# A graph layer with two layer norms: in the dense stage, 1/tot on VectorE through PSUM, x added on GpSimd, one root for both variances

### What does this kernel compute?

```python
agg = segment_sum(msg, src)            # 100000 x 48
tot = segment_sum(mj, src)             # 100000
agg = agg / clip(tot, 1e-8)[:, None]
y = h + agg                            # h is x
mu = mean(y, axis=-1); var = mean(square(y - mu), axis=-1)
g = (y - mu) / sqrt(var + 1e-5) * gamma + beta
out = layernorm(x + g)                 # the same norm, without gamma and beta
```

### What does the change do?

VectorE now makes the product with 1/tot (1/tot is written to PSUM, `p_rt`, for two slices at once on every second turn), and GpSimd adds x. The multiplication by 1/deviation is on all 17 rows on GpSimd; the one by gamma is on 12 rows on GpSimd and 5 on VectorE, which reads gamma from PSUM (`p_gam`). The squares of slice n-2 and of slice n-5 lie side by side, so that one sum, one root and one reciprocal of 34 columns serve both variances. ScalarE scales 12 output rows and not 14, VectorE 5. The PSUM ring of z has 3 places and not 4. The pipeline's loop is unrolled over 12 turns and not 4, with 10 turns ahead of it and not 6.

```diff
@@ -58,8 +58,8 @@
 CA = 10
 TRING = 4
 NST = XJ // CJ
-TPEEL = 6
-assert (NST - TPEEL) % TRING == 0
+TPEEL = 10
+assert (NST - TPEEL) % 12 == 0
 ARENA = 14744
 BK = 65
 assert NST * CJ == XJ
@@ -74,8 +74,10 @@
 SET_VTS = 39
 SET_TOTAL = 45
 TRAIL = 7
-OA, OB, OC = 7, 11, 14
-UA = 15
+OA, OC = 8, 12
+GA = 12
+ZRING = 3
+UNROLL = 12
 SPLIT = ((0, CA), (CA, CJ))
 LAST = 6
 
@@ -174,11 +176,11 @@
         edge_end = at[0]
 
         at[0] = 0
-        agg_t = [carve3(CJ, S) for _ in range(TRING)]
+        agg_all = carve3(TRING * CJ, S)
+        agg_t = [agg_all[:, q * CJ:(q + 1) * CJ, :] for q in range(TRING)]
         y_t = [carve3(CJ, H) for _ in range(TRING)]
         z_t = [carve3(CJ, H) for _ in range(TRING)]
-        sq1 = carve3(CJ, H)
-        sq2 = carve3(CJ, H)
+        sq = carve3(2 * CJ, H)
 
         gam = sb("gam", [P, 1, H], F32)
         bet = sb("bet", [P, 1, H], F32)
@@ -188,12 +190,10 @@
         mean_w = sb("mean_w", [P, P], F32)
         ones = sb("ones", [BK, P], BF16)
         bet_k = sb("bet_k", [BK, 1, H], BF16)
-        rm = sb("rm", [P, CJ, 1], F32)
-        rt = [sb(f"rt{n}", [P, CJ, 1], F32) for n in range(2)]
-        ss = [sb(f"ss{n}", [P, CJ, 1], F32) for n in range(2)]
-        sd = [sb(f"sd{n}", [P, CJ, 1], F32) for n in range(2)]
-        rs1 = [sb(f"rs1_{n}", [P, CJ, 1], F32) for n in range(2)]
-        rs2 = [sb(f"rs2_{n}", [P, CJ, 1], F32) for n in range(TRING)]
+        rm = sb("rm", [P, 2 * CJ, 1], F32)
+        ss = sb("ss", [P, 2 * CJ, 1], F32)
+        sd = sb("sd", [P, 2 * CJ, 1], F32)
+        rs = [sb(f"rs{n}", [P, 2 * CJ, 1], F32) for n in range(2)]
         bet_part = sb("bet_part", [P, 1, H], BF16)
         vsum = [sb(f"vsum{n}", [P, CJ, 1], F32) for n in range(2)]
 
@@ -204,6 +204,8 @@
         p_agg = ps[2][:, 0, :]
         p_look = [ps[3][:, n, :] for n in range(2)]
         p_z = ps
+        p_gam = ps[ZRING][:, 0, 64:64 + H].rearrange("p (j k) -> p j k", j=1)
+        p_rt = [ps[ZRING][:, n, 0:2 * CJ].rearrange("p (j k) -> p j k", k=1) for n in range(2)]
 
 
         s_w = sem("s_w")
@@ -254,9 +256,10 @@
 
         s_agg = [sem(f"s_agg{q}") for q in range(TRING)]
         s_out = [sem(f"s_out{q}") for q in range(TRING)]
-        s_rm, s_rt, s_t, s_y, s_q1, s_s1, s_d1, s_r1, s_u, s_v, s_vs, s_pv, s_z, s_q2, s_s2, s_d2, s_r2, s_o, s_op, s_ud = (
-            sem(n) for n in ("s_rm", "s_rt", "s_t", "s_y", "s_q1", "s_s1", "s_d1", "s_r1", "s_u", "s_v", "s_vs",
-                             "s_pv", "s_z", "s_q2", "s_s2", "s_d2", "s_r2", "s_o", "s_op", "s_ud"))
+        s_rm, s_rt, s_t, s_y, s_q1, s_q2, s_ss, s_sd, s_rs, s_u, s_v, s_vs, s_pv, s_z, s_o, s_op = (
+            sem(n) for n in ("s_rm", "s_rt", "s_t", "s_y", "s_q1", "s_q2", "s_ss", "s_sd", "s_rs", "s_u", "s_v", "s_vs",
+                             "s_pv", "s_z", "s_o", "s_op"))
+        s_gam, s_vd = sem("s_gam"), sem("s_vd")
 
         block = ctx.enter_context(nc.Block())
 
@@ -278,9 +281,9 @@
 
             for n in range(TPEEL):
                 body(n, n, lambda lag, n=n: n >= lag)
-            with eng.Fori(0, (NST - TPEEL) // TRING) as i:
-                for k in range(TRING):
-                    body(i * TRING + (TPEEL + k), TPEEL + k, lambda lag: True)
+            with eng.Fori(0, (NST - TPEEL) // UNROLL) as i:
+                for k in range(UNROLL):
+                    body(i * UNROLL + (TPEEL + k), TPEEL + k, lambda lag: True)
             for n in range(NST, NST + LAST):
                 body(n, n, lambda lag, n=n: n - lag < NST)
 
@@ -451,21 +454,17 @@
                 if on(3):
                     k, q = n - 3, (f - 3) % TRING
                     pool.wait_ge(s_u, k + 1)
-                    pool.wait_ge(s_ud, k + 1)
-                    nc.gpsimd.tensor_tensor(y_t[q], y_t[q], gam[:, :, :].broadcast_to([P, CJ, H]), ALU.mult).then_inc(s_v, 1)
+                    nc.gpsimd.tensor_tensor(y_t[q][:, 0:GA, :], y_t[q][:, 0:GA, :], gam[:, :, :].broadcast_to([P, GA, H]),
+                                            ALU.mult).then_inc(s_v, 1)
+                if on(1):
+                    k, q = n - 1, (f - 1) % TRING
+                    pool.wait_ge(s_t, k + 1)
+                    nc.gpsimd.tensor_tensor(y_t[q], y_t[q], xc[:, bass.ds(k * CJ, CJ), :], ALU.add).then_inc(s_y, 1)
                 if on(2):
-                    k, q, h = n - 2, (f - 2) % TRING, (f - 2) % 2
-                    pool.wait_ge(s_r1, k + 1)
-                    nc.gpsimd.tensor_tensor(y_t[q][:, 0:UA, :], y_t[q][:, 0:UA, :], rs1[h][:, 0:UA, :].broadcast_to([P, UA, H]),
+                    k, q = n - 2, (f - 2) % TRING
+                    pool.wait_ge(s_rs, n - 1)
+                    nc.gpsimd.tensor_tensor(y_t[q], y_t[q], rs[f % 2][:, 0:CJ, :].broadcast_to([P, CJ, H]),
                                             ALU.mult).then_inc(s_u, 1)
-                if on(0):
-                    q = f % TRING
-                    pool.wait_ge(s_rt, n + 1)
-                    if f >= TRING:
-                        pool.wait_ge(s_vs, n - (TRING - 1))
-                        pool.wait_ge(s_pv, n - (TRING - 1))
-                    nc.gpsimd.tensor_tensor(y_t[q], agg_t[q][:, :, 0:H], rt[f % 2][:, :, :].broadcast_to([P, CJ, H]),
-                                            ALU.mult).then_inc(s_t, 1)
 
             turns(pool, turn_t)
 
@@ -555,48 +554,38 @@
             evacuate(NCH - 1, NCH - 1)
 
 
-            def scaled(k, f, a, b):
+            def scaled(f, h, a, b):
 
                 q = f % TRING
                 for j in range(a, b):
-                    last = nc.scalar.activation(z_t[q][:, j, :], row_z(q, j, j + 1)[:, 0, :], ACT.Copy, scale=rs2[q][:, j, :])
+                    last = nc.scalar.activation(z_t[q][:, j, :], row_z(f % ZRING, j, j + 1)[:, 0, :], ACT.Copy,
+                                                scale=rs[h][:, CJ + j, :])
                 return last
 
             def turn_t(n, f, on):
                 if on(6):
-                    act.wait_ge(s_r2, n - 5)
-                    scaled(n - 6, f - 6, 0, OA)
-                if on(2):
-                    k = n - 2
-                    act.wait_ge(s_s1, k + 1)
+                    act.wait_ge(s_rs, n - 2)
+                    act.wait_ge(s_out[(f - 6) % TRING], nth(n - 6, f - 6, TRING, 16))
+                    act.wait_ge(s_op, n - 5)
+                    scaled(f - 6, (f - 1) % 2, 0, OA)
+                if on(2) or on(5):
+                    a, b = 0 if on(2) else CJ, 2 * CJ if on(5) else CJ
+                    act.wait_ge(s_ss, n - 1)
                     if f >= 3:
-                        act.wait_ge(s_r1, k)
-                    nc.scalar.activation(sd[0][:, :, :], ss[0][:, :, :], ACT.Sqrt, scale=1.0 / H, bias=eps[:, :]).then_inc(s_d1, 1)
+                        act.wait_ge(s_rs, n - 2)
+                    nc.scalar.activation(sd[:, a:b, :], ss[:, a:b, :], ACT.Sqrt, scale=1.0 / H, bias=eps[:, :]).then_inc(s_sd, 1)
                 if on(6):
-                    act.wait_ge(s_op, n - 5)
-                    scaled(n - 6, f - 6, OA, OB)
-                if on(5):
-                    k = n - 5
-                    act.wait_ge(s_s2, k + 1)
-                    if f >= 6:
-                        act.wait_ge(s_r2, k)
-                    nc.scalar.activation(sd[1][:, :, :], ss[1][:, :, :], ACT.Sqrt, scale=1.0 / H, bias=eps[:, :]).then_inc(s_d2, 1)
+                    scaled(f - 6, (f - 1) % 2, OA, OC).then_inc(s_o, 1)
+                if on(1):
+                    k, q = n - 1, (f - 1) % TRING
+                    act.wait_ge(s_y, k + 1)
+                    nc.scalar.activation(sq[:, 0:CJ, :], y_t[q], ACT.Square).then_inc(s_q1, 1)
                 if on(4):
                     k, q = n - 4, (f - 4) % TRING
                     act.wait_ge(s_z, k + 1)
-                    if f >= 5:
-                        act.wait_ge(s_s2, k)
                     for a, b in SPLIT:
-                        last = nc.scalar.activation(sq2[:, a:b, :], row_z(q, a, b), ACT.Square)
+                        last = nc.scalar.activation(sq[:, CJ + a:CJ + b, :], row_z((f - 4) % ZRING, a, b), ACT.Square)
                     last.then_inc(s_q2, 1)
-                if on(6):
-                    scaled(n - 6, f - 6, OB, OC).then_inc(s_o, 1)
-                if on(1):
-                    k, q = n - 1, (f - 1) % TRING
-                    act.wait_ge(s_y, k + 1)
-                    if f >= 2:
-                        act.wait_ge(s_s1, k)
-                    nc.scalar.activation(sq1, y_t[q], ACT.Square).then_inc(s_q1, 1)
 
             turns(act, turn_t)
 
@@ -770,61 +759,67 @@
                                    xc[:, lo:XJ, :], ALU.mult, ALU.add).then_inc(s_xd, 1)
 
 
+            dve.wait_ge(s_agg[0], 32)
+            V.tensor_copy(p_gam, gam[:, :, :]).then_inc(s_gam, 1)
+
             def turn_t(n, f, on):
                 if on(4):
                     k, q, h = n - 4, (f - 4) % TRING, (f - 4) % 2
                     dve.wait_ge(s_v, k + 1)
```

(110 more changed lines are left out.)

### Where does the old version spend its time?

How to read it: one execution, slowest core, us unless ns; L and a number is a source line. 1 busy time by engine, 2 the same in 40 slices (tenths; PEclk the granted TensorE clock), 3 DMA queues, 4 the chain that set the end, 5 groups by cost and what they waited for, 6 DMA issues and landing times.

```text
span 942.4 us, 14048 instructions
## 1 busy us (share of the span) xinstructions
PE 648.9 (69%) x3490; PEld 506.1 (54%) x3490; DVE 653.2 (69%) x2214; ACT 498.4 (53%) x1466; POOL 782.3 (83%) x551
## 2 busy tenths in 40 slices
PE   0759587766555566767866765784288888888885
PEld 0558576655555566657856765673144444444442
DVE  5557665666666666666645544563599999999995
ACT  0637443444444444444434433440278888888887
POOL 7778878787788787887878788876699999999992
PEclk9877756677777766675555565655599999999998
DMA  7995544434344444444443443322424444444432
GB/s 259 416 390 122 106 76 74 78 66 78 77 81 81 80 81 76 67 79 66 81 80 50 80 82 49 65 15 11 139 80 144 160 158 147 143 147 158 161 107 106
DMA packets 76090, 106.40 MB, mean 113 GB/s; under 512 B 36978, under 2 KB 55938, under 8 KB 74242
## 3 DMA queue, kind: packets, MB, share of 16 engines
q1 hardware_dynamic: 40416, 94.75, 30.7%
q0 software_dynamic: 34496, 9.96, 14.4%
q10 hardware_dynamic: 1122, 1.04, 0.4%
HBM read 61.92 MB, written 43.79 MB: 112 GB/s over the span
## 4 chain that ended last, share of the span: by engine, by line
POOL 36%; issue 24%; DMA 19%; DVE 14%; ACT 3%; PE 2%; ACTq 1%; DVEq 0%; SPq 0%; POOLq 0%
POOL sums L436 28%; DMA sums<-arena 15%; POOL arena L422 8%; DVE vsum L779 3%; DMA arena<-in_attr 3%; DVE ss L791 3%; DVE arena L822 1%; DVE arena L826 1%; DVE rs L797 1%; ACT arena L562 1%; ACT arena L534 1%; DVE rs L818 1%; DVE rt L813 1%; DMA bet<-in_beta 1%; PE ps L947 0%
## 5 line engine op out<-in xcount | busy, mean ns | idle before, releaser
L436 POOL DMA_INDIRECT sums<-arena x196 | 319.4, 1630 | 75.1 <-issue 57.2
L422 POOL DMA_INDIRECT arena<-in_table,arena x196 | 200.0, 1021 | 59.6 <-issue 53.8
L891 PE MATMUL ps<-arena 128*128 128x196 bf16 x784 | 129.1, 353 | 120.9 <-ACT arena L498 120.5
L891 PEld LDWEIGHTS ps<-arena 128*128 128x128 bf16 x784 | 108.1, 143 | 134.5 <-ACT arena L498 127.1
L904 PEld LDWEIGHTS ps<-arena 128*128 128x128 f32 x980 | 173.9, 269 | 11.4 <-DVE arena L757 2.4
L904 PE MATMUL ps<-arena 128*128 128x49 f32 x980 | 167.2, 344 | 2.3 <-DVE arena L757 2.3
L498 ACT ACTIVATE arena<-arena 128x512 bf16<-128x512 int32 x196 | 129.8, 711 | 22.8 <-DVE arena L669 11.5
L562 ACT ACTIVATE arena<-ps,rs 128x48 f32<-128x48 f32 x644 | 140.5, 339 | 0.0
L505 ACT ACTIVATE arena<-ps,arena 128x512 bf16<-128x512 f32 x49 | 33.6, 686 | 150.0 <-PE ps L849 150.0
L467 POOL TENSOR_TENSOR arena<-arena,rt 128x816 f32<-128x816 f32 x46 | 105.6, 2295 | 6.1 <-DVE rt L813 6.1
L534 ACT ACTIVATE arena<-ps 128x196 f32<-128x196 f32 x49 | 16.4, 335 | 162.2 <-DMA sums<-arena 147.9
(11 more groups left out here) (108 smaller groups left out, 1149.0 us busy)
## 6 DMA issues: line engine op xcount, KB each, us to landing
sums<-xc SPq DMA_DIRECT2D x14, 1372.0 KB, 23.6
out<-arena SPq DMA_DIRECT2D x45, 408.0 KB, 2.7
xc<-in_x SPq DMA_DIRECT2D x44, 408.0 KB, 4.6
arena<-in_src_row SPq DMA_DIRECT2D x49, 256.0 KB, 3.6
arena<-sums SPq DMA_DIRECT2D x45, 220.5 KB, 2.8
arena<-sums SPq DMA_DIRECT2D x45, 196.0 KB, 2.7
arena<-in_attr SPq DMA_DIRECT2D x49, 80.0 KB, 4.1
arena<-in_table,arena POOLq DMA_INDIRECT x196, 3.4
```

Of the source, the lines that this page charges most:

```text
L422: pool.indirect_dma_start(tg[r][:, t, :], None, table, bass.IndirectOffsetOnAxis(ap=cols[:, g:g + 1], axis=0)).then_inc(s_tg[r], 16)
L436: pool.indirect_dma_start(sums, bass.IndirectOffsetOnAxis(ap=idx[r][:, t:t + 1], axis=0), agg[q][:, t, :], None, compute_op=ALU.add).then_ ...
L891: last = mm(p_look[g][:, b * ZW:(b + 1) * ZW], above[f % 2][:, k, t * P:(t + 1) * P], zdiff[:, k, :], start=(k == 0), stop=(k == ZK - 1))
```

### How long did it take before?

| | before |
|---|---|
| median of 3 runs (lowest to highest) | 944.71 us (942.73 to 949.34) |
| profiled execution: its time, its span | 944.61 us, 942.4 us |
| dense stage, first VectorE instruction to the end | 665.25 to 942.4 us |
| busy in the 40 us from 840 us: PE, DVE, ACT, POOL | 33.75, 40.00, 34.08, 40.00 us |
| mean of one, 760 to 920 us, DVE: add of x (L822), each of three sums over rows (L779, L785, L791) | 1884, 987 to 989 ns |
| the same, DVE, small ones: L826, L803, L797, L807, L813, L818 | 295, 276, 250, 245, 251, 222 ns |
| the same, POOL: 1/tot (L467), gamma (L455), 1/deviation (L459) | 2314, 1927, 1486 ns |
| the same, ACT: square of y (L599), squares of z (L590, two), roots (L574, L583) | 884, 623 and 512, 339 and 363 ns |
| granted TensorE clock, 690 to 940 us | 0.99 |

### What happened to the run time?

Slower: a run takes 0.79% more time than it did.

The change made the kernel slower: 950.97 us (median of 9 runs, 949.52 to 955.5), against 945.19 us for the kernel before in 9 runs beside them. The ratio is 1.0079, with a 95% interval of 1.0061 to 1.0096. The profiled execution after has a span of 947.8 us; before it was 942.4 us.

What follows compares the result with a forecast made beforehand. VectorE and GpSimd bind each other in the dense stage; after the change VectorE sets the pace at 5.2 us per turn. From 944.7 us, 18 saved and 2 lost give 929 us, range 918 to 943.

Steps and rivals of the forecast that it cites:

- the term for the clip and its reciprocal in VectorE's sum: Dense stage, VectorE: the shared clip and reciprocal of tot were put at 0.25 us per turn.
- a gain of 0.4: Dense stage: a turn was to fall from 5.6 to 5.2 us, on some 44 turns, 18 us.
- the sentence that no large VectorE instruction would have both inputs in SBUF: Dense stage, after the change: an add with two SBUF operands had cost each engine about 0.8 to 0.9 us per turn.
- a whole-slice product with one operand in PSUM: VectorE's multiplication by 1/tot in the dense stage, put at 0.95 us; PSUM-operand multiplications were taken not to wait for GpSimd.
- the prediction's strongest case against itself: Dense stage: a PSUM operand doesn't free the shared port; turn 6.1 us, time 967 us; slower by over 1% had 0.14.
- VectorE would need 5.2 us per turn: Dense stage: VectorE's instructions and its wait for the root sum to 5.2 us per turn, so VectorE sets the pace.
- the root would stand uncovered: Dense stage, VectorE: a wait of 0.40 us for the root, no longer covered by other work.
- GpSimd's terms of 1.35, 1.90 and 1.56 us: Dense stage, GpSimd per turn: gamma on 12 rows, the add of x, the deviation on 17 rows; about 4.85 us with gaps.
- The later start: Start of the dense stage: the first turn needs two slices of sums, the second 2.4 us later, so 2 us lost.
- The risk that sums must be there a turn earlier: Dense stage: a smaller risk that both slices of sums must be there one turn earlier on every second turn; no size given.

### Why was the prediction wrong?

The forecast was 929 us, with 918 to 943 as the range; the kernel took 950.97.

**Main cause.** The clip of tot, a VectorE tensor_scalar of 34 columns from SBUF to SBUF, waits for GpSimd's running multiplication to end. It takes 1.50 us in place of 0.2 to 0.3 on 17 of its 23 times, and everything behind it on VectorE moves back. A turn with it takes 6.78 us, and took 5.55 us where the clip got in ahead. With only the clip's output moved to PSUM the kernel took 927.36 us, 24 us less, the clip 0.21 us and the turn with it 5.48: 17 waits of 1.30 us are 22 us. From the reciprocal of turn 2 to that of turn 45, without what lies ahead of and behind them, the time fell from 247.4 to 224.7 us. With the clip made in SBUF by a tensor_tensor whose constant is in PSUM it took 930.39. With the same tensor_scalar placed directly behind the reciprocal, mostly before that multiplication starts, it took 934.62. With one clip per slice, and so a wait on every turn, it took 986.98.

**The step that failed** is the term for the clip and its reciprocal in VectorE's sum: 0.25 us per turn, from their durations. Where the clip waited, the two took 1.88 us from the clip's start to the instruction behind them (807.71 to 809.59), 0.94 per turn; with the clip's output in PSUM 0.59 us (810.86 to 811.45), 0.30 per turn. So 0.25 was nearly right for what they need and left out the wait of 1.3 us on most second turns. Over the 43 turns it is some 0.5 us per turn, which turned a gain of 0.4 into a loss of 0.15 (5.75 against 5.60 us). Of the two it is the clip that waits: the reciprocals of 34 columns took 0.37 us beside GpSimd or not. Behind the term stands the sentence that no large VectorE instruction would have both inputs in SBUF. Two inputs in SBUF are not the only thing that makes an instruction wait, and its size doesn't matter: a short one pays the rest of GpSimd's instruction, whatever its own length (1.49 us with 17 columns, 1.50 with 34).

**The trace of before showed it.** Its timeline has this:

```profile
675.62 1.90 POOL L455 TENSOR_TENSOR arena<-arena,gam 128x816 f32<-128x816 f32 x1
...
676.76 0.80 DVE L803 TENSOR_SCALAR rm<-arena 128x17 f32<-128x17 f32 x1
...
798.74 1.91 POOL L455 TENSOR_TENSOR arena<-arena,gam 128x816 f32<-128x816 f32 x1
...
800.40 0.28 DVE L803 TENSOR_SCALAR rm<-arena 128x17 f32<-128x17 f32 x1
...
800.61 1.49 POOL L459 TENSOR_TENSOR arena<-arena,rs 128x720 f32<-128x720 f32 x1
```

The clip of 17 columns took 0.18 us with GpSimd idle (at 665.25), 0.80 at 676.76, where it ended just after GpSimd's multiplication (677.52), and 0.28 in the steady state, where it stood directly behind the reciprocal and found only the last 0.25 us of a GpSimd instruction ahead of it (798.74 to 800.65). The change put it 0.54 us behind the start of the reciprocal, and there GpSimd's multiplication by 1/deviation, which starts 0.44 us behind that reciprocal, is ahead in all clips from 702 us on. The mean of 276 ns in the table of before was that of a good place, not of the instruction.

**The Trainium skill agrees.** SBUF — State Buffer, section "Who interferes with whom", has it that VectorE and GpSimd share one pair of SBUF ports, that whoever starts first holds it for its whole instruction, and that copy, cast and tensor_scalar, when their operands meet certain conditions, can take it in a two-port mode although they have a single input. By that rule the clip can wait, and an instruction with one input in SBUF and without the mode doesn't. That agrees with 1.50 us for the clip, 0.20 as a tensor_tensor with one input in PSUM, and 0.21 with its output in PSUM, if that output keeps it out of the mode; the mode itself no trace shows. The same section excludes tensor_reduce on this chip; the sums of this kernel took 1.00 and 1.84 us beside a running GpSimd instruction.

**What was right.** That a whole-slice product with one operand in PSUM doesn't wait: 0.99 us in the middle of a GpSimd instruction of 1.56. With 1/tot put back into SBUF, and the clip in PSUM, the product took 1.48 and 2.01 us in turn and the kernel 959.39 us against 927.36, so to make the product on VectorE and the add of x on GpSimd brings no gain (945.19 us before) unless 1/tot is in PSUM; the prediction's strongest case against itself priced a wait of this kind at 0.9 us per turn, and it measured 0.7 (5.93 against 5.22). That VectorE would need 5.2 us per turn without further waits: 5.22 with the clip in PSUM. That the root would stand uncovered at 0.40 us per turn: 0.39. GpSimd's terms of 1.35, 1.90 and 1.56 us were 1.41, 1.91 and 1.56.

**Smaller terms.** The later start, because the first turn needs two slices of sums, was put at 2 us, and this size was right: from the arrival of the first slice to the reciprocal of the first root, in turn 2, it took 6.3 us before (665.25 to 671.57) and 8.6 after (663.31 to 671.95), 2.3 more. The starts of turn 2 themselves, 671.57 and 671.95 us, hide it, because the first slice came 1.9 us earlier in the profiled execution after. Neither the change nor any edit made on it touches the edge stage ahead of it, and yet this moment lay between 663.3 and 669.3 us in the profiles of these kernels, so a few us of a difference between two kernels can come from there. The end of the stage, from turn 45 on, became 1.7 us shorter, which the forecast did not have. So that 927.36 us, with the clip in PSUM, lies so near the forecast of 929 is in part luck. The risk that sums must be there a turn earlier exists but is small: 1.7 us in two waits between 700 and 920 us, with the clip in PSUM.

**What stays open.** Why the stage did not stay in the good order of 691 us, where the clip comes ahead of GpSimd, was read from the starts only: at 691.58 GpSimd's add still ran and its multiplication could start only at 691.77, and from 702 us on GpSimd was free early enough. The run with the clip directly behind the reciprocal comes near it by another way, and no run held the order of 691 us itself. Nor was the rest of the change (one sum and one root for both variances, gamma in PSUM, fewer rows on ScalarE, the ring of three, the longer loop) taken back part by part: only the whole is measured. Why the end of the stage became shorter was not followed up.

### What carries over to other kernels?

When VectorE and GpSimd both work on SBUF, go through all of VectorE's instructions, the short ones too, and ask of each what it shares with GpSimd; here two kinds waited, those with two inputs in SBUF and the tensor_scalar from SBUF to SBUF. Price such an instruction at the rest of the GpSimd instruction that will be running when it starts, and let its output be in PSUM, or make it a tensor_tensor whose constant is in PSUM, or place it ahead of what releases GpSimd. A duration that differs between the first turns and the steady state, with the same columns, is the sign to look for in the trace before.

### What did the runs show of the hardware?

- A tensor_scalar of 34 columns from SBUF to SBUF took 0.19 us ahead of GpSimd and 1.57 us when it started 0.03 us after GpSimd (858.00 against 857.97 us); the wait is counted as busy time of VectorE, not as idle time. With its output in PSUM it took 0.21 us in the same place.
- Where the clip and GpSimd's multiplication both started at 806.22 us (clip directly behind the reciprocal), the clip took its 0.19 us and GpSimd's multiplication 1.61 in place of 1.56: the order that costs VectorE 1.3 us costs GpSimd 0.05 the other way round.
- A VectorE reciprocal of 34 columns from SBUF to SBUF did not wait: 0.37 us at 807.17 with GpSimd's add running until 807.61, and 0.37 at 802.26 with GpSimd idle.
- GpSimd's tensor_tensor of 816 columns took 1.56 us where one input is a single value repeated along the 48 columns of a row (1/deviation, 1/tot), and 1.91 where both inputs have a value of their own in each column (gamma, x).
